# Output products behind the next unit's transposes in a gated cross-attention block

## The diff under test

TensorE's slot is put in another order, and the other engines' orders follow. O^T gets two buffers and P three. Output weights of group 0 are loaded and split earlier, those of groups 0 and 7 on VectorE. The first layer norm's rows 4 to 7 are written by ScalarE, and the first projection of the second half runs ahead of the transposes of rows 2 and 3. The LN2 of rows 4 to 7 runs after the attention, its transposes among the first FFN steps; gate 0 and up 0 run in the last two attention slots.

```diff
-    DVE_BLOCKS = 3
+    dve_blocks = [("v", 0, 0), ("v", 0, 1), ("k", 0, 0)] + [("o", g, h) for g in (0, G - 1) for h in range(HPG)]
+    pool_blocks = [blk for blk in blocks if blk not in dve_blocks]
...
-        ot_hi = sb("ot_hi", [P, HPG * P], F32R)
-        ot_lo = sb("ot_lo", [P, HPG * P], F32R)
+        ot_hi = sb("ot_hi", [P, 2, HPG * P], F32R)
+        ot_lo = sb("ot_lo", [P, 2, HPG * P], F32R)
...
-        prob = sb("prob", [P, 2, HPG, P])
-        rows = sb("rows", [P, 2, DM])
+        prob = sb("prob", [P, 3, HPG, P])
...
+        rows_first = prob[:, 0:2, :, :].rearrange("p n h k -> p n (h k)")
+        rows_last = q_rot[:, 0, 0:2, :]
...
 TensorE, start
             project_v(0, 7)
+            project_rope((0, 1, 0))
             first_transpose_x(2)
             first_transpose_x(3)
-            project_rope((0, 1, 0))
...
             scores(1)
             project_rope((0, 1, 3))
+            scores(2)
             project_rope((0, 1, 4))
             spread_probs(0)
-            scores(2)
+            scores(3)
...
 TensorE, slot u
                     if u == 0:
-                        scores(3)
                         project_rope(units[0])
                         weigh_values(0)
                         spread_probs(1)
                         project_rope(units[1])
                         continue
-                    project_out(u - 1)
                     weigh_values(u)
                     if u + 1 < UNITS:
                         spread_probs(u + 1)
+                    project_out(u - 1)
...
-                    if g == G - 1 and b >= 3:
-                        last_transpose_x(b - 3)
-            gate(0)
+                    if g == G - 1 and 2 <= b <= 5:
+                        last_transpose_x(b - 2)
+                    if g == G - 1 and b == 6:
+                        gate(0)
+                    if g == G - 1 and b == 7:
+                        up(0)
             project_out(UNITS - 1)
+            gate(1)
+            last_transpose_x(4)
+            up(1)
             last_transpose_x(5)
-            up(0)
-            gate(1)
-            last_transpose_x(6)
-            up(1)
-            last_transpose_x(7)
             down(0)
             for t in range(1, STEPS):
                 if t + 1 < STEPS:
                     gate(t + 1)
                     up(t + 1)
+                if t <= 2:
+                    last_transpose_x(t + 5)
                 down(t)
...
 ScalarE, new: rows 4 to 7 of the first layer norm
+            def ln_row(b):
+                act.wait_ge(ln_shift, 1)
+                act.wait_ge(xt_done, b - 1)
+                act.activation(rows_first[:, b % 2, :], acc[:, b, :], ACT.Identity,
+                               bias=shift[:, b:b + 1], scale=rstd[:, b:b + 1]).then_inc(ln_rows_act, 1)
...
 VectorE, start
             split_v(0, 7)
-            first_xn(2)
-            first_xn(3)
             for b in range(HALF, B):
                 ln_stat(b, b)
             for b in range(HALF, B):
                 ln_moments(b, b)
             ln_add_eps(HALF, B, B)
+            first_xn(2)
+            first_xn(3)
             rotate((0, 1, 0))
-            ln_row(4)
-            ln_row(5)
+            ln_shifts()
...
 VectorE, slot u
-                    add_out(u - 1)
                     split_outputs(u)
                     if u + 1 < UNITS:
                         split_probs(u + 1)
+                    if g == G - 1 and b == 0:
+                        for h in range(HPG):
+                            split_w(("o", g, h))
+                    add_out(u - 1)
...
 VectorE, after the last slot
             add_out(UNITS - 1)
-            ln_last(B - 1)
-            last_xn(5)
+            for b in range(HALF, B):
+                ln_last(b)
```

More of the change, by code:

```diff
@@ L77, in gated_cross_attention_block @@
     blocks = [("v", 0, 0), ("v", 0, 1), ("k", 0, 0)] + [("q", 0, h) for h in range(HPG)]
-    blocks += [("k", 1, 0)] + [("q", 1, h) for h in range(3)]
+    blocks += [("o", 0, h) for h in range(HPG)] + [("k", 1, 0)] + [("q", 1, h) for h in range(3)]
     for g in range(G):
-        blocks += [("o", g, h) for h in range(HPG)]
+        if g >= 1:
+            blocks += [("o", g, h) for h in range(HPG)]
         for b in range(B):
@@ L134, in gated_cross_attention_block @@
         rstd = sb("rstd", [P, B])
+        shift = sb("shift", [P, B])
         minus_half = sb("minus_half", [P, B])
@@ L145, in gated_cross_attention_block @@
         ps_x_first = [bank[4], bank[3]]
-        ps_x_last = [bank[0], bank[1], bank[0], bank[1], bank[7], bank[3], bank[4], bank[3]]
+        ps_x_last = [bank[0], bank[1], bank[0], bank[1], bank[3], bank[4], bank[7], bank[2]]
         ps_gate = [bank[0], bank[1]]
         ps_up = [bank[2], bank[7]]
-        ps_y = [bank[5], bank[6], bank[4], bank[3]]
+        ps_y = [bank[5], bank[6], bank[3], bank[4]]
         FW = 3 * DM
@@ L158, in gated_cross_attention_block @@
         hid = [prob[:, n, :, :].rearrange("p h k -> p (h k)") for n in range(2)]
-        hid_hi = [pt_hi, ot_hi]
-        hid_lo = [pt_lo, ot_lo]
+        hid_hi = [ot_hi[:, n, :] for n in range(2)]
+        hid_lo = [ot_lo[:, n, :] for n in range(2)]
         ident_in, tables_in, mask_in, gates_in = sem("ident_in"), sem("tables_in"), sem("mask_in"), sem("gates_in")
@@ L169, in gated_cross_attention_block @@
         c_hi_ok, c_lo_ok, c_lo_dve_ok = sem("c_hi_ok"), sem("c_lo_ok"), sem("c_lo_dve_ok")
-        ln_stats, ln_aggr, ln_var, ln_rstd, ln_rows, ln_rows_pool = (
-            sem(n) for n in ("ln_stats", "ln_aggr", "ln_var", "ln_rstd", "ln_rows", "ln_rows_pool"))
+        ln_stats, ln_aggr, ln_var, ln_rstd, ln_shift, ln_rows, ln_rows_act, ln_rows_pool = (
+            sem(n) for n in ("ln_stats", "ln_aggr", "ln_var", "ln_rstd", "ln_shift", "ln_rows", "ln_rows_act",
+                             "ln_rows_pool"))
         half_ok = sem("half_ok")
@@ L228, in weight, with weight_split @@
             return (fw_hi if hi else fw_lo)[n % 2][:, at:at + DM]
+        def weight_split(blk):
+            if blk in dve_blocks:
+                return w_lo_dve_ok, dve_blocks.index(blk) + 1
+            return w_lo_ok, pool_blocks.index(blk) + 1
         block = ctx.enter_context(nc.Block())
@@ L243, in load_w @@
                 if n >= RING:
[L244 to L247, removed]
+                    sp.wait_ge(*weight_split(blocks[n - RING]))
                 if kind == "q":
@@ L281, in _ @@
             sp.dma_start(gate_in[:, :], gates).then_inc(gates_in, 16)
+            for h in range(HPG):
+                load_w(("o", 0, h))
             load_w(("k", 1, 0))
@@ L285, in _ @@
             for g in range(G):
-                for h in range(HPG):
-                    load_w(("o", g, h))
+                if g >= 1:
+                    for h in range(HPG):
+                        load_w(("o", g, h))
                 for b in range(B):
@@ L309, in weights_ready @@
             def weights_ready(blk):
[L310 to L314, removed]
+                pe.wait_ge(*weight_split(blk))
             def context_ready(b):
@@ L324, in keep_clock, with transpose_x @@
                     pe.matmul(bank[3][:, 0:P], idn[:, :], idn[:, :], start=True, stop=True)
-            def transpose_x(b, ps):
+            def transpose_x(b, rows, ps):
                 for k in range(KC):
@@ L331, in first_transpose_x @@
             def first_transpose_x(b):
-                pe.wait_ge(ln_rows, b + 1)
+                if b < HALF:
+                    pe.wait_ge(ln_rows, b + 1)
+                else:
+                    pe.wait_ge(ln_rows_act, b - HALF + 1)
                 if b >= 2:
                     pe.wait_ge(xn_lo_ok, b - 1)
-                transpose_x(b, ps_x_first[b % 2])
+                transpose_x(b, rows_first, ps_x_first[b % 2])
             def last_transpose_x(b):
                 pe.wait_ge(ln_rows_pool, b + 1)
-                if b >= 2:
+                if b in (2, 3):
                     pe.wait_ge(xn_lo_ok, B + b - 1)
-                transpose_x(b, ps_x_last[b])
+                elif b in (6, 7):
+                    pe.wait_ge(hid_ok, b - 4)
+                transpose_x(b, rows_last, ps_x_last[b])
             def project_v(pair, b):
@@ L392, in spread_probs @@
                 for h in range(HPG):
-                    mm = pe.transpose(ps_pt[:, h * P:(h + 1) * P], prob[:, u % 2, h, :], idn[:, :])
+                    mm = pe.transpose(ps_pt[:, h * P:(h + 1) * P], prob[:, u % 3, h, :], idn[:, :])
                 mm.then_inc(pt_done, 1)
@@ L411, in project_out @@
                     c = slice(h * P, (h + 1) * P)
-                    product(ps_wo[:, :], (ot_hi[:, c], ot_lo[:, c]), (wo_hi[:, h, :], wo_lo[:, h, :]),
+                    product(ps_wo[:, :], (ot_hi[:, u % 2, c], ot_lo[:, u % 2, c]), (wo_hi[:, h, :], wo_lo[:, h, :]),
                             h == 0, h == HPG - 1).then_inc(wo_done, 1)
@@ L431, in up @@
             def up(t):
-                if t >= 2:
```

(101 more changed lines are left out.)

## What the kernel has to compute

```python
# x, ctx: 8 x 128 x 512; 32 query heads, 8 key/value heads of width 128; D_FF = 1376
xn = layernorm(x)
q, k, v = rope(xn @ wq), rope(ctx @ wk), ctx @ wv          # per head
w = softmax(where(mask, q k^T / sqrt(128), -1e9))           # 4 query heads share one k, v
x = x + tanh(g_xattn) * (concat(w @ v) @ wo)
xn = layernorm(x)
x = x + tanh(g_ffn) * ((silu(xn @ W_gate^T) * (xn @ W_up^T)) @ W_down^T)
```

## The kernel as it stood

| | |
|---|---|
| time, median of 3 | 796.03 us |
| profiled execution: its own time, span | 797.04 us, 795.2 us |
| TensorE busy | 770.6 us, 97% |
| VectorE, ScalarE, GpSimd busy | 52%, 50%, 51% |
| mean DMA rate | 58 GB/s |

### Its profile

The page is one execution under the profiler, slowest core; times in us unless marked ns, Lnnn a source line. Parts: engine busy times, 40 slices in busy tenths (PEclk is TensorE's granted clock), DMA queues, the critical chain, the costliest instruction groups (busy, mean ns, idle before and its releaser), DMA issues.

```text
span 795.2 us, 11003 instructions
## 1 busy us (share of the span) xinstructions
PE 770.6 (97%) x3944; PEld 651.7 (82%) x3944; DVE 413.3 (52%) x701; ACT 394.0 (50%) x1050; POOL 407.8 (51%) x315
## 2 busy tenths in 40 slices
PE   7897999999999999999999999999798999999998
PEld 7785888888888888888888888888677888888886
DVE  6955656555456556555565555565576322232223
ACT  5655556545654664555556546545454433324231
POOL 4556536624555474257457234733577554645551
PEclk9997999999999999999999999999899999999999
DMA  9412101200120120012002001200110233352301
GB/s 317 136 41 67 31 10 40 80 1 10 59 66 14 40 80 1 1 41 80 28 27 80 14 1 40 80 1 1 53 41 27 80 101 98 93 159 85 111 30 53
DMA packets 25492, 46.12 MB, mean 58 GB/s; under 512 B 2912, under 2 KB 3552, under 8 KB 25440
## 3 DMA queue, kind: packets, MB, share of 16 engines
q1 hardware_dynamic: 25440, 45.43, 19.1%
HBM read 43.32 MB, written 2.10 MB: 57 GB/s over the span
## 4 chain that ended last, share of the span: by engine, by line
PE 66%; DVE 16%; ACT 8%; POOL 6%; issue 3%; DMA 1%; SPq 0%; ACTq 0%; DVEq 0%; POOLq 0%
PE bank L305 20%; PE bank L307 20%; PE bank L306 20%; PE bank L384 4%; ACT prob L589 4%; POOL wo_lo L920 3%; DVE rope_c L755 3%; PE bank L393 2%; DVE nmax L778 2%; DVE rope_s L759 2%; DVE bank L775 2%; DVE ot_lo L702 2%; ACT swap L578 2%; POOL q_rot L948 2%; DVE pt_lo L702 1%
## 5 line engine op out<-in xcount | busy, mean ns | idle before, releaser
L953 POOL TENSOR_TENSOR prob<-prob,rinv 128x512 f32<-128x512 f32 x64 | 87.2, 1363 | 244.1 <-DVE rinv L782 243.9
L589 ACT ACTIVATE prob<-bank,nmax 128x128 f32<-128x128 f32 x256 | 90.5, 366 | 163.8 <-DVE nmax L778 163.8
L755 DVE TENSOR_TENSOR rope_c<-bank,tables 128x512 f32<-128x512 f32 x80 | 55.3, 691 | 200.0 <-ACT swap L578 164.2
L920 POOL TENSOR_TENSOR c_lo<-raw,c_hi 128x512 fp32r<-128x512 f32 x66 | 92.2, 1420 | 78.9 <-ACT c_hi L559 78.9
L305 PE MATMUL bank<-wo_hi,ot_hi 128*128 128x512 f32 x256 | 103.2, 403 | 11.4 <-DVE ot_lo L702 6.6
L305 PE MATMUL bank<-xn_hi,wq_hi 128*128 128x512 f32 x256 | 103.3, 404 | 0.0
L307 PE MATMUL bank<-wo_hi,ot_lo 128*128 128x512 f32 x256 | 101.7, 397 | 0.0
L306 PE MATMUL bank<-wo_lo,ot_hi 128*128 128x512 f32 x256 | 101.7, 397 | 0.0
L306 PE MATMUL bank<-xn_lo,wq_hi 128*128 128x512 f32 x256 | 100.5, 393 | 0.0
L307 PE MATMUL bank<-xn_hi,wq_lo 128*128 128x512 f32 x256 | 100.5, 392 | 0.0
L948 POOL TENSOR_TENSOR q_rot<-rope_c,rope_s 128x512 f32<-128x512 f32 x64 | 82.9, 1295 | 30.8 <-DVE rope_s L759 30.8
(11 more groups left out here) (95 smaller groups left out, 1673.8 us busy)
## 6 DMA issues: line engine op xcount, KB each, us to landing
raw<-in_w_ffn SPq DMA_DIRECT2D x66, 256.0 KB, 2.6
raw<-in_wq SPq DMA_DIRECT2D x32, 256.0 KB, 2.7
raw<-in_wo SPq DMA_DIRECT2D x32, 256.0 KB, 2.7
q_rot<-in_ctx_t SPq DMA_DIRECT2D x8, 256.0 KB, 5.6
raw<-in_wv SPq DMA_DIRECT2D x8, 256.0 KB, 2.7
raw<-in_wk SPq DMA_DIRECT2D x8, 256.0 KB, 2.8
acc<-in_x SPq DMA_DIRECT2D x8, 256.0 KB, 6.8
out<-acc SPq DMA_DIRECT2D x8, 256.0 KB, 2.1
```

The lines of the kernel that those rows point to most:

```text
L589: e = act.activation(prob[:, u % 2, h, :], ps_s[u % 2][:, h * P:(h + 1) * P], ACT.Exp, bias=nmax[:, u % 2, h:h + 1], scale=-1.0, accum_out ...
L755: dve.tensor_tensor(heads(rope_c[:, :]), heads(ps_rope[n % 2][:, :]), over_heads(cos_k if unit[2] == 0 else cos_q), ALU.mult).then_inc(cos ...
L920: return pool.tensor_tensor(out_lo, whole, f32(hi), ALU.subtract)
L953: pool.tensor_tensor(p4, p4, rinv[:, u % 2, :].unsqueeze(2).broadcast_to([P, HPG, P]), ALU.mult).then_inc(prob_ok, 1)
```

## Expected

TensorE, busy 97% of the span, was taken as the bound, with gains only at the edges. Net 8 us from the last group and 3 us from the start gave 796 - 11 = 785 us, range 776 to 792.

## On the chip

Slower: a run takes 2.4% more time than it did.

The changed kernel takes 816.28 us (median of 4 runs, 815.11 to 818.46), beside 797.0 us for the kernel before in the same comparison: a ratio of 1.0245, with a 95% interval of 1.0209 to 1.0281. It is slower by 19.3 us. The profiled span is 813.3 us with TensorE busy for 778.3 us (96%).

A forecast was written before the change was run, and what follows sets the result against it.

The forecast's parts named there:

- 2 to 4 us of new stops for rows 4 to 7: Second half's LN2, started only after the last output product: new TensorE stops before its transposes, 2 to 4 us lost.
- 3.6 us of clock behind 7.4 us of stops: Last attention group: work lost to the lowered clock after the 4.1 us stop and 3.3 us of O^T stops, nearly recovered.
- The prediction's way to a slower end: Stop before the second half's transposes reaches 8 us, clock drops, start loses its 3 us: 799 us; any slower result 0.04.
- The 11 us that the last group was to give: Last attention group: stops at and behind 564 us, with their lost clock, nearly go: 11 us gained before new LN2 stops.
- the 4.1 us stop: TensorE's stop at 564 us in the last group, expected nearly to go with weight splits on VectorE and products moved later.
- a stop of about 3 us for the low parts of rows 2 and 3: Start: TensorE waits about 3 us, as VectorE does statistics first and the projection no longer covers the splits.
- The wait for P^T: Start, first product of group 0: waits for the next unit's P^T as long as before for O^T, 3.3 us.
- The forecast gain of 3 us: Start of the kernel: net 3 us gained, from some clock and the third row wait.
- the third wait for rows: Start: the third wait for normalised rows, counted with some clock as what remains of the gain, net 3 us together.
- the stop of 3.3 us that pulls the clock down: First product of group 0 at the start: its 3.3 us wait stays, for P^T now instead of O^T.

## Looking back

### Why the prediction was wrong

The forecast was 785 us, 11 us faster; the kernel took 816.28 us, 19.3 us slower (ratio 1.0245, interval 1.0209 to 1.0281).

**The main cause is where the change puts the second layer norm.** It wants the transposes of rows 0 to 3 one slot earlier, and makes rows 4 to 7 only after the last output product, with the weights of the next FFN steps behind them on GpSimd. With the transposes one slot later the kernel took 809.42 us; with rows 4 and 5 back in the attention slots, and row 7 behind the first of these weights, 807.81 us; with both 803.68 us. That is 12.6 of the 19.3 us. In the profiled executions, from the last projection on, both edits gave back 14.7 of the 16.6 us that the change had cost there. With both, no stop for rows or weights was left there, where the changed kernel had 3.55, 3.10, 1.95 and 4.46 us of them.

**The price of the second half.** The prediction allowed 2 to 4 us of new stops for rows 4 to 7, without the lower clock behind them, though on the side of the gain it had counted 3.6 us of clock behind 7.4 us of stops. The traces show 1.95 us before the first transposes and 4.46 us before the third FFN step, with a granted clock of 0.94 to 0.95 around them; undoing this part alone gave 8.5 us. The row and its power were counted, but not what waits behind them: GpSimd works in order, four rows at 2.7 us held it from 626.5 to 637.3 us, and the weights came behind. Just before it had been idle for 17.4 us, while the sums of rows 4, 5 and 6 stood ready from 609.5, 613.8 and 619.9 us. The prediction's way to a slower end came near: it named GpSimd doing power and row in turn, with a stop of 8 us before the transposes. That stop was 1.95 us; the weights behind the rows, which cost 4.46 us, and everything in the next point it left out.

**The rows of the first half.** The prediction put them at nothing. Yet the change moves their transposes one slot earlier, and slots without projections last only some 6 us. Before, the transposes of row 0 began 12.7 us behind the end of its output product (573.1 to 585.77 us), and the row was ready 1.4 us ahead of them. From the end of an output product the chain to a finished row took 9.2 us in the changed kernel: from the last product's end near 576.7 us, through the addition, the statistics and GpSimd's normalised P (1.04 us), weight split (1.27 us), power (0.56 us) and row (2.08 us), to 585.9 us. TensorE was there at 582.4 us, 5.7 us behind the product, and stood still for 3.55 us, and after the restart worked at the low clock. Two of the four transposes did so.

**The 11 us that the last group was to give.** This step failed as well: the stops for O^T and for the output weights (7.5 us) did go, but others took their place. With the layer norm's placement undone, the last group still stopped for 5.6 us on the low part of P^T and 2.2 us on the addition, and from the last projection on the span was 238.7 us against 236.8 us before. Moving the output product behind the transposes gives the O^T chain time, and takes it from the P^T chain. With projections in a slot both have time (no stop from 100 to 560 us); without them, P^T waited in every run with the new order, and O^T in the kernel before. Restoring the old slot order in the last group alone, with the rest of the change kept, took 814.83 us (interval 1.0202 to 1.0232), which can't be told from the whole change. VectorE's splits ended the 4.1 us stop, but delayed the addition behind them: putting the addition first took 2.7 us off (803.68 to 801.03 us). In that run the span from the last projection on was 236.0 us: 0.8 us below the kernel before is all that was left of the 11 us.

**The start.** The prediction of a stop of about 3 us for the low parts of rows 2 and 3 was right in size (3.18 us). It gave two reasons: VectorE's statistics, and the projection that no longer covers the low parts. With the statistics behind the low parts again the stop was still 2.36 us, so they make 0.8 us of it at most; VectorE then waited for ScalarE, which does the halves of the earlier projection first. That the missing cover makes the rest fits the traces, but no run moved the projection back. The wait for P^T was also as forecast (3.38 us for 3.3). Missed was a new stop of 2.62 us: the scores of unit 2 come earlier, and wait for the exponentials of unit 0 to leave their bank. The forecast gain of 3 us was to be some clock and the third wait for rows. That wait stayed (1.44 us, before 1.64), and the stop of 3.3 us that pulls the clock down was expected to stay: from 70 to 100 us the clock rose only from 0.89 to 0.94, while from 20 to 40 us it fell from 1.00 to 0.91. In place of the gain the start lost 1.5 us in the changed kernel's profile. That figure is rough: in six profiles with this start the last projection came 1.4 to 5.4 us later than in the one profile of the kernel before.

**What stays open.** With all these edits, VectorE's order at the start included, the kernel took 800.20 us, 0.16 to 0.43% more than the kernel before. From the last projection on it took 237.6 us, and 236.0 us without the last edit, beside 236.8 us before. So most of the rest probably lies in the start, but no run undid the start as a whole. Nor did a run put the old slot order back together with the layer norm's placement, so what the new order itself is worth in the last group is not shown.

The Trainium skill, page "TensorE: Matmul & The Clock Gate", section "Wait — 56ns, not 53.3ns?", states that matmuls of 512 columns start 426.7 ns apart on a cold array and 215.7 ns apart on a warm one. The cold number agrees with this trace (0.43 us behind the stops). The warm number does not: here, where each matmul has new weights, they start 0.23 us apart, and this case goes by that.

### What to carry to other kernels

When work is moved behind something else, follow each engine's queue from the moved item to the next thing that the bounding engine needs from that queue; an engine that is busy half the time can still hold up everything if its idle time lies ahead of the work and its rows stand in front of the weights. A new order that covers one chain uncovers another, so price the slots with the least filler work, and not the full ones. Count each stop with the matmuls that run at half the clock behind it: here 10.1 us of added stops came with 6.5 us more, most of it at the low clock.

### What the runs showed of the hardware

VectorE's splits of weights, with both inputs in SBUF, lost as much time as GpSimd's work overlapped them. Four of them took 3.38 us in the changed kernel, where GpSimd's rotary sum overlapped their first 1.03 us, and 2.72 us with the addition first, where it overlapped 0.38 us: without the overlap 2.35 and 2.34 us. In the five other traces it is 2.36 to 2.37 us. The splits of the changed kernel, and the rotary sums that the overlaps are read from, first in the changed kernel, then with the addition first:

```profile
567.10 3.38 DVE L732 TENSOR_TENSOR wo_lo<-raw,wo_hi 128x512 fp32r<-128x512 f32 x4
```

```profile
566.85 1.28 POOL L988 TENSOR_TENSOR q_rot<-rope_c,rope_s 128x512 f32<-128x512 f32 x1
```

```profile
569.90 1.29 POOL L987 TENSOR_TENSOR q_rot<-rope_c,rope_s 128x512 f32<-128x512 f32 x1
```

The Trainium skill, page "SBUF — State Buffer", section "Who interferes with whom", says that such operations contend with GpSimd's reads; these traces agree with that. So moving splits from GpSimd to VectorE made them pay for GpSimd's other work.

The start varies from one profiled execution to another, with the same instructions: the first transposes of rows came at 18.72 us in the changed kernel and at 21.53 us with both layer-norm edits. In the latter the first products of V started 0.21 us apart, in the former 0.12 us, nearly the ratio of the clock's two levels. The column of the granted clock shows nothing of it: it reads 1.00 over the first 10 us of both. Profiles of two kernels are therefore compared here from a common point, the last projection, and not from the start.
